# Attention block on one core: keys and queries made separately, scores as 64x64 products

## Chip, cores and metric

One core of a Trainium2 chip. The metric is the device time of one execution in microseconds (us), lower is better. Given are three runs of the kernel before and one profiled execution of it.

## What is computed

4096 tokens of 128 features, in 64 sequences of 64. Cross attention with 16 heads of 64, then a routed feed-forward block with 8 experts:

```
q, k, v = layernorm(x) @ Wq, ctx @ Wk, ctx @ Wv            (16 heads of 64)
x = x + softmax(q @ k.T / 8) @ v @ Wo
z = rms_norm(layernorm(x)) * scale;  e = argmin_e |z - centroid_e|^2
x = x + layernorm(x) + (a * silu(g)) @ down_w[e],   a, g = split(z @ up_w[e])
```

All arithmetic is fp32. Large products are made as three products of rounded (fp32r) high and low parts.

## The kernel before

Each engine's program is written out by hand with semaphores. Tokens go in 32 tiles of 128 (two sequences each), four tiles to a group. One step of a tile s of group g does the scores of tile s, the attended values (`attend`) of tile s-1, the output projection of tile s-2, and a quarter of the keys of group g+1 with the values of tile s+1. Group 0 and group 7 are written out apart (in group 7 there is no next group), groups 1 to 6 are a loop of three turns of two groups.

**The fold.** Since q.k = ln(x) Wq_h (Wk_h)^T ctx, the prologue multiplies the two weights of each head once (`fold`, L549 to L557) to 16 matrices of 128x128, splits them into high and low parts (`parts`) and then forms one folded key per head, `keys` (L570): three 128x128 by 128x512 products into one PSUM bank. `scores` (L583) multiplies the turned layer norm `xT` (128x64 stationary) with the folded keys of eight heads (128x512 moving), four products, each of two instructions. The two score banks are S_BANK[0] and [1], one for each sequence of the tile.

**TensorE's order in a step** (L716 to L762): scores(s); first head of the next keys; turn of the probabilities of s-1, half 0 (`turn_probs`, L592); projection of s-2 (`project`, L618); turn, half 1; second head; values of s+1, half 0 and 1 (`context_values`, L576); attend(s-1) (L607), 32 products of 64x64 as 64 instructions; for t=1 the turn of the next x (`turn_x`, L564), for t=2 that of the normed rows (`turn_normed`, L626); third head; for t=2 the routing dots (L633), third/fourth head. Ranks (L640) stand between the two values at t=3. Keys and values share the two banks KV_BANK[0] and [1] in turn.

**The other engines.** ScalarE (L827 to L977) copies every bank out of PSUM: four heads, two values, two turned halves, two attended banks in a step, besides the exponentials (`exps`, L851). VectorE (L979 on) does maximum and subtraction (`less_top`, L1002), sums (`sum_up`, L1010), the residual (L1015), the statistics of the next x at t=0 (`measure_x`, L996), those of the new rows at t=1 (`measure_x2`, L1024), the choice of the expert at t=3 (L1040) and the places (L1058). GpSimd multiplies by the inverse sums (`normalise`, L479) and does the row norms (L428 to L445) and the scatter (L496).

The feed-forward phase after the last tile (from about 404 us) is not touched.

## Time and profile before

| | us |
|---|---|
| median of 3 runs | 496.5 (493.99 to 497.26) |
| profiled execution, device time | 493.32 |
| its span, first to last instruction | 491.6 |
| TensorE busy (products) | 436.8, 89% of the span |
| ScalarE busy | 277.6, 56% |
| VectorE busy | 246.0, 50% |
| GpSimd busy | 242.5, 49% |
| granted TensorE clock, mean | 0.971 |

The profiled execution is 1.7 us longer than its span, and 3.2 us shorter than the median. The end of a product is modelled in the trace, so the start of one row to the start of the next is the better measure of what a piece takes on TensorE.

### The profile page before, as it was taken

What the parts mean: (1) busy time and instruction counts of PE and PEld (TensorE: products, weight loads), DVE (VectorE), ACT (ScalarE), POOL (GpSimd) and SP (SyncE); (2) the same over time, 40 slices, a digit from 0 to 9 for tenths busy, and PEclk for the clock granted to TensorE, in tenths of its full rate; (3) what the DMA queues carried; (4) which work ended last, traced back from release to release, by engine and by line L of the source; (5) the groups of instructions that cost most, each with busy time, mean ns of one, the idle gap of its engine ahead of it and who ended that gap; (6) DMA issues with size and microseconds to landing.
All of it is one profiled execution on the core that took longest, in us unless ns stands there. A gap on an engine that the chain in (4) does not pass through costs nothing.

```text
span 491.6 us, 12281 instructions
## 1 busy us (share of the span) xinstructions
PE 436.8 (89%) x4299; PEld 313.1 (64%) x4300; DVE 246.0 (50%) x699; ACT 277.6 (56%) x573; POOL 242.5 (49%) x277
## 2 busy tenths in 40 slices
PE   3999999999998999999989999999987727999990
PEld 3846667666665776667657666767666413888870
DVE  2254445364635654654555365636748461554550
ACT  3857656675575667566756665575764121555540
POOL 1532224726454463448245736554375430677773
PEclk9999999999999999999999999999998958999996
DMA  9800100001001101100010001000000033444410
GB/s 253 276 23 24 44 1 23 23 23 46 23 24 48 39 5 43 45 23 23 23 47 23 23 23 45 24 23 33 13 2 24 23 122 90 120 118 116 118 56 0
DMA packets 24689, 25.47 MB, mean 52 GB/s; under 512 B 2707, under 2 KB 20245, under 8 KB 24640
## 3 DMA queue, kind: packets, MB, share of 16 engines
q1 hardware_dynamic: 20160, 17.20, 12.4%
q0 software_dynamic: 2864, 6.50, 3.7%
q10 hardware_dynamic: 1616, 1.06, 0.7%
q8 instruction: 38, 0.62, 0.5%
q14 instruction: 11, 0.09, 0.1%
HBM read 17.19 MB, written 8.08 MB: 51 GB/s over the span
## 4 chain that ended last, share of the span: by engine, by line
PE 78%; ACT 6%; DVE 4%; issue 4%; DMA 3%; POOL 2%; SPq 1%; POOLq 0%; DVEq 0%
PE bank L572 17%; PE bank L587 11%; PE bank L623 11%; PE bank L580 10%; PE bank L613 7%; PE bank L818 7%; PE bank L597 5%; PE bank L802 4%; ACT kp L845 2%; PE bank L636 2%; ACT attended L863 2%; PE bank L809 2%; DMA values<-wq_t 1%; ACT xnT L883 1%; PE bank L567 1%
## 5 line engine op out<-in xcount | busy, mean ns | idle before, releaser
L482 POOL TENSOR_TENSOR soft<-soft,inv 128x1024 f32<-128x1024 f32 x32 | 60.9, 1904 | 123.0 <-DVE inv L1013 123.0
L845 ACT COPY kp<-bank 128x512 f32<-128x512 f32 x128 | 74.5, 591 | 73.4 <-PE bank L572 69.1
L572 PE MATMUL bank<-rounded,parts 128*128 128x512 f32 x384 | 113.7, 419 | 0.0
L1006 DVE TENSOR_REDUCE top<-bank 128x8 f32<-128x512 f32 x64 | 43.9, 685 | 132.2 <-PE bank L587 132.2
L572 PEld LDWEIGHTS bank<-rounded,parts 128*128 128x128 f32 x384 | 65.6, 190 | 33.6 <-issue 22.9
L587 PE MATMUL bank<-kp,xT 128*64 128x512 f32 x256 | 62.0, 605 | 9.6 <-issue 4.8
L623 PE MATMUL bank<-wo_sb,attended 128*128 128x128 f32 x512 | 63.7, 278 | 0.2 <-ACT attended L863 0.2
L623 PEld LDWEIGHTS bank<-wo_sb,attended 128*128 128x128 f32 x512 | 61.0, 195 | 0.7 <-ACT attended L863 0.7
L580 PE MATMUL bank<-rounded 128*128 128x512 f32 x192 | 57.3, 412 | 1.4 <-ACT kp L845 1.1
L858 ACT COPY turned<-bank 128x512 f32<-128x512 f32 x64 | 37.6, 587 | 24.1 <-PE bank L597 24.1
L536 POOL DMA_INDIRECT out<-kp,numbers x40 | 39.9, 998 | 13.1 <-POOL spare_p L297 12.9
L1007 DVE TENSOR_TENSOR soft<-bank,top 128x512 f32<-128x512 f32 x64 | 44.2, 691 | 2.2
L849 ACT COPY values<-bank 128x512 f32<-128x512 f32 x64 | 37.6, 587 | 13.2 <-PE bank L580 9.6
L863 ACT COPY attended<-bank 128x512 f32<-128x512 f32 x64 | 34.4, 589 | 18.3 <-PE bank L613 18.3
L580 PEld LDWEIGHTS bank<-rounded 128*128 128x128 f32 x192 | 33.6, 188 | 17.3 <-ACT kp L845 10.6
L597 PE MATMUL bank<-ident,soft 128*128 128x128 f32 x256 | 39.2, 276 | 3.0 <-issue 2.2
L587 PEld LDWEIGHTS bank<-kp,xT 128*64 128x64 f32 x256 | 15.6, 136 | 39.1 <-issue 37.1
L613 PEld LDWEIGHTS bank<-turned,values 64*64 64x64 f32 x2048 | 32.8, 134 | 11.7 <-issue 10.8
L1012 DVE TENSOR_REDUCE total<-soft 128x16 f32<-128x1024 f32 x32 | 38.7, 1211 | 2.8 <-ACT soft L854 2.8
L501 POOL DMA_INDIRECT sorted_rows<-rows,place_u x32 | 34.0, 1062 | 10.7 <-issue 10.7
L613 PE MATMUL bank<-turned,values 64*64 64x64 f32 x2048 | 37.2, 221 | 0.7 <-ACT turned L858 0.7
L597 PEld LDWEIGHTS bank<-ident,soft 128*128 128x128 f32 x256 | 30.9, 142 | 10.2 <-issue 4.0
(149 smaller groups left out, 580.3 us busy)
## 6 DMA issues: line engine op xcount, KB each, us to landing
kp<-sorted_rows SPq DMA_DIRECT2D x40, 130.0 KB, 2.1
ctxT<-ctx_t SPq DMA_DIRECT2D x9, 256.0 KB, 2.9
xres<-x SPq DMA_DIRECT2D x8, 256.0 KB, 2.8
xin<-x SPq DMA_DIRECT2D x8, 256.0 KB, 3.4
upw<-up_w SPq DMA_DIRECT2D x1, 2048.0 KB, 11.7
out<-kp,numbers POOLq DMA_INDIRECT x40, 2.4
sorted_rows<-pad_row ACTq DMA_DIRECT2D x4, 130.0 KB, 3.1
sorted_rows<-pad_row SPq DMA_DIRECT2D x4, 130.0 KB, 3.7
```

The source lines that it names most:

```text
L482: nc.gpsimd.tensor_tensor(rows_of, rows_of, inv[:, b2].unsqueeze(2).to_broadcast([P, HEADS, SEQ]), ALU.mult).then_inc(normed, 1)
L536: pool.indirect_dma_start(out=out, out_offset=bass.IndirectOffsetOnAxis(ap=numbers[:, k + n:k + n + 1], axis=0), in_=fout[:, k + n, :], in ...
L572: last = mm(bank[:, :], a[:, h, :], c[:, par], start=(n == 0), stop=(n == 2))
L580: last = mm(KV_BANK[half][:, :], c[:, par, at], w[:, half], start=(n == 0), stop=(n == 2))
L587: last = mm(S_BANK[b][p * SEQ:(p + 1) * SEQ, :], xT[:, par, at], kp[:, par, p:HEADS:2, at], start=True, stop=True, skip_group_check=True)
L597: last = nc.tensor.transpose(T_BANK[:, j * P:(j + 1) * P], soft[:, b2, 4 * half + j].rearrange("p b k -> p (b k)"), ident[:])
L613: last = mm(O_BANK[b][p * HD:(p + 1) * HD, j * SEQ:(j + 1) * SEQ], values[r, slot, h * HD:(h + 1) * HD], turned[r, b2, h * SEQ:(h + 1) * SEQ],
L623: last = mm(Y_BANK[:, 0:D], attended[:, b2, j, :], wo_sb[:, j, :], start=(j == 0), stop=(j == PAIRS - 1))
L845: copy(kp[:, par, h, :], bank[:]).then_inc(kp_out, 1)
L863: copy(attended[:, b2, :, b * SEQ:(b + 1) * SEQ], O_BANK[b][:].rearrange("p (j q) -> p j q", q=SEQ)).then_inc(o_out, 1)
L1006: seq.then(v.tensor_reduce(top[:, b], bank, AX_X, ALU.max))
L1007: v.tensor_tensor(soft[:, b2, :, b, :], bank, top[:, b].unsqueeze(2).to_broadcast([P, PAIRS, SEQ]), ALU.subtract).then_inc(shifted, 1)
```

## The change

The weights are not folded. `Wk` and `Wq` come in untransposed, in four pieces of 128x512, are rounded by ScalarE and rested by VectorE, and give 16 "units" of 128 rows: units 0 to 7 are the keys of two heads each, from the context; units 8 to 15 the queries of two heads each, from the turned x, which is now itself split into high and low parts (`x_hi`, `x_lo`). A unit costs what a head of keys cost: three 128x128 by 128x512 products. A score is then a product over 64 rows: 32 products of 64x64 a tile, as 64 instructions. The score banks now hold even and odd heads, and `scores_ready` comes once a tile. In each step VectorE copies the unit of place 3 and half 1 of the values, and ScalarE the rest. KV_BANK[0] takes unit 0, unit 2 and values(0) in turn, KV_BANK[1] unit 1, unit 3 and values(1); each waits for the copy of what was in the bank, and values(1) so waits for VectorE's copy of unit 3. In the prologue the weights' rounding and rests alternate with the copies of the first units, and the turn of x stands behind unit 7; unit 8 waits for x_hi and x_lo. On VectorE the rest of x (`turned_x_rest`) stands behind `measure_x2` at t=1. In the last group the projection of tile 30 stands ahead of the turns of tile 31. The order of the step is new; the last product of values(1) is preceded by the waits of both attend(s-1) and scores(s+1), so that these two run one behind the other.

```diff
+            def weights(n, src):
+                r = slice(n * WEIGHT_PIECE, (n + 1) * WEIGHT_PIECE)
+                of = slice((n % 2) * WEIGHT_PIECE, (n % 2 + 1) * WEIGHT_PIECE)
+                sp.dma_start(qk_raw[:, r], src[:, of]).then_inc(weights_in[n], 16)
+
             sp.dma_start(ctxT[:, 0, :], ctxt_v[0]).then_inc(ctx0_in, 16)
-            sp.dma_start(wqT, wq_t.rearrange("(c p) d -> p c d", p=P)).then_inc(qk_weights_in, 16)
-            sp.dma_start(xres[:, 0], x_v[0]).then_inc(xres_in, 16)
+            weights(0, wk)
+            weights(1, wk)
+            weights(2, wq)
+            weights(3, wq)
...
-            def keys(h, par, bank):
-                for n, (a, c) in enumerate(((a_hi, c_hi), (a_hi, c_lo), (a_lo, c_hi))):
-                    last = mm(bank[:, :], a[:, h, :], c[:, par], start=(n == 0), stop=(n == 2))
-                last.then_inc(kp_ready, 1)
+            def unit(u, par, bank):
+
+                at = slice(u * P, (u + 1) * P)
+                hi, lo = (c_hi[:, par], c_lo[:, par]) if u < UNITS // 2 else (x_hi[:], x_lo[:])
+                for n, (w, c) in enumerate(((w_hi, hi), (w_hi, lo), (w_lo, hi))):
+                    last = mm(bank[:, :], w[:, at], c, start=(n == 0), stop=(n == 2))
+                last.then_inc(unit_ready, 1)
 
             def context_values(t, par, half, then=None):
...
             def scores(t, par):
-                for b in range(2):
-                    at = slice(t * P + b * SEQ, t * P + (b + 1) * SEQ)
-                    for p in range(2):
-                        last = mm(S_BANK[b][p * SEQ:(p + 1) * SEQ, :], xT[:, par, at], kp[:, par, p:HEADS:2, at],
-                                  start=True, stop=True, skip_group_check=True)
-                    last.then_inc(scores_ready, 1)
+                for i in range(HEADS // 4):
+                    for b in range(2):
+                        at = slice(t * P + b * SEQ, t * P + (b + 1) * SEQ)
+                        for odd in range(2):
+                            r = slice(odd * HD, (odd + 1) * HD)
+                            for c in range(2):
+                                last = mm(S_BANK[odd][c * SEQ:(c + 1) * SEQ, (2 * i + b) * SEQ:(2 * i + b + 1) * SEQ],
+                                          qk[r, par, PAIRS + 2 * i + c, at], qk[r, par, 2 * i + c, at],
+                                          start=True, stop=True, skip_group_check=True)
+                last.then_inc(scores_ready, 1)
 
...
+            def scores_waits(s, g, t):
+                pe.wait_ge(shifted, 2 * s)
+                if t == 0:
+                    pe.wait_ge(unit_act_out, ON_ACT * (g + 1))
+                    pe.wait_ge(unit_dve_out, ON_DVE * (g + 1))
...
+                    def after_waits():
+                        if follows:
+                            attend_waits(s - 1)
+                        if has_next or t < TPG - 1:
+                            scores_waits(s + 1, g + (t + 1) // TPG, (t + 1) % TPG)
+
+                    scores(t, par)
+                    if has_next:
+                        if t == 0:
                             pe.wait_ge(c_hi_out, g + 2)
                             pe.wait_ge(c_lo_out, g + 1)
-                    if t == 2 and has_next:
-                        pe.wait_ge(xT_out, g + 2)
-                    if t == 3 and has_prev:
-                        pe.wait_ge(dots_taken, g)
-                    if follows:
-                        pe.wait_ge(shifted, 2 * s)
-                    scores(t, par)
-                    if has_next:
-                        next_head(0)
+                        if t == 2:
+                            pe.wait_ge(x_hi_out, g + 2)
+                            pe.wait_ge(x_lo_out, g + 2)
+                        next_unit(0)
                     if follows:
                         turn_probs(s - 1, (t + 1) % 2, 0)
+                    if has_next:
+                        next_unit(1)
                     if valued:
-                        project(s - 2, t % 2)
+                        project(s - 2, t % 2, 0)
+                    if has_next:
+                        next_unit(2)
+                    if valued:
+                        project(s - 2, t % 2, 1)
                     if follows:
                         turn_probs(s - 1, (t + 1) % 2, 1)
-                    if has_next:
-                        next_head(1)
-                    if has_next or t < TPG - 1:
-                        next_values(0)
-                    if t == 3 and has_prev:
-                        pe.wait_ge(shifted, 2 * s + 1)
-                        ranks(g - 1)
-
-                    if has_next or t < TPG - 1:
-                        next_values(1)
-                    else:
-                        attend_waits(s - 1)
-                    if follows:
-                        attend(s - 1, (t + 3) % TPG, (t + 1) % 2)
                     if t == 1 and has_next:
                         pe.wait_ge(shifted, 2 * s + 1)
                         turn_x(g + 1)
                     if t == 2 and has_prev:
                         pe.wait_ge(shifted, 2 * s + 1)
                         turn_normed(g - 1, 1 - par)
+                    if t < TPG - 1 or has_next:
+                        next_values(0)
                     if has_next:
-                        next_head(2)
+                        next_unit(3)
                     if t == 2 and has_prev:
                         pe.wait_ge(shifted, 2 * s + 2)
                         dots(g - 1)
                     if t == 3 and has_prev:
+                        pe.wait_ge(shifted, 2 * s + 1)
+                        ranks(g - 1)
+                    if t == 1 and has_next:
+                        pe.wait_ge(x_hi_out, g + 2)
+                        pe.wait_ge(x_lo_out, g + 2)
+                    if t == 2 and has_prev:
+                        pe.wait_ge(dots_taken, g)
+                    if t == 3 and has_prev:
                         pe.wait_ge(ranks_taken, g)
-                    if has_next:
-                        next_head(3)
+                    if t < TPG - 1 or has_next:
+                        next_values(1, after_waits)
+                    else:
+                        after_waits()
+                    if follows:
+                        attend(s - 1, (t + 3) % TPG, (t + 1) % 2)
 
...
             def group(g, par, has_prev, has_next):
                 for t in range(TPG):
                     s = TPG * g + t
                     follows = t >= 1 or has_prev
+                    valued = t >= 2 or has_prev
 
                     def head(place):
                         if has_next:
-                            keys_out(g + 1, HEADS_PER_STEP * t + place, 1 - par, KV_BANK[place % 2])
-
+                            unit_out(g + 1, UNITS_PER_STEP * t + place, 1 - par, KV_BANK[place % 2])
+
+                    if valued:
+                        attended_out(s - 2, t % 2)
+                    head(0)
+                    if follows:
+                        probs_out(s - 1, (t + 1) % 2, 0)
                     if t == 3 and has_next:
 
                         sc.wait_ge(ctxT_in, 16 * (g + 2))
                         sc.wait_ge(v_ready, 8 * (g + 1))
                         context_rounded(g + 2, par)
-                    head(0)
-                    if follows:
-                        probs_out(s - 1, (t + 1) % 2, 0)
+                    if t == 3 and has_prev:
+                        square_rows(g - 1, 1 - par, (2, 3))
+                    head(1)
                     exps(s, t % 2)
+                    head(2)
                     if follows:
                         probs_out(s - 1, (t + 1) % 2, 1)
-                    head(1)
+                    if t == 1 and has_next:
+                        turned_x(g + 1)
                     if has_next or t < TPG - 1:
-                        values_out(s + 1, (t + 1) % TPG, 0)
+                        if t == 2 and has_prev:
+                            normed_out(g - 1)
+                        values_out(s + 1, (t + 1) % TPG)
+                    if t == 2 and has_prev:
+                        square_rows(g - 1, 1 - par, (0, 1))
+                        take_dots(g - 1)
                     if t == 3 and has_prev:
                         take_ranks(g - 1)
-                    if has_next or t < TPG - 1:
-                        values_out(s + 1, (t + 1) % TPG, 1)
-                    if follows:
-                        attended_out(s - 1, (t + 1) % 2)
-                    if t == 1 and has_next:
-                        turned_x(g + 1, 1 - par)
-                    if t == 2 and has_prev:
-                        normed_out(g - 1)
-                        square_rows(g - 1, 1 - par)
-                    head(2)
-                    if t == 2 and has_prev:
-                        take_dots(g - 1)
-                    head(3)
...
                         add_norms(g - 1)
                         choose(g - 1)
+                    sum_up(s, t % 2)
                     if t >= 2:
                         add_residual(s - 2, g, t - 2, par)
                     elif has_prev:
                         add_residual(s - 2, g - 1, t + 2, 1 - par)
-                    sum_up(s, t % 2)
                     if t == 1 and has_prev:
                         measure_x2(g - 1, 1 - par)
+                    if t == 1 and has_next:
+                        turned_x_rest(g + 1)
+                    if has_next:
+                        unit_out(g + 1, UNITS_PER_STEP * t + 3, 1 - par, KV_BANK[1])
+                    if has_next or t < TPG - 1:
+                        values_out(s + 1, (t + 1) % TPG)
                     if t == 3 and has_prev:
                         places(g - 1, 1 - par)
```

## Rows read from the trace of the kernel before

**Rows 1.** Windows view, loop of the attention phase: busy by engine, granted clock, DMA share
```profile
60.00:345.00 285.00, 272.81 (x2974) 191.72 (x2973) 149.50 (x392) 180.35 (x353) 145.47 (x133) 1.00 0.09 28
```

**Rows 2.** Timeline, TensorE products, group 3: start, us, what, idle before
```profile
203.06 1.94 PE L587 MATMUL bank<-kp,xT 128*64 128x512 f32 x8 [0.95 <-ACT kp L845]
...
213.52 1.94 PE L587 MATMUL bank<-kp,xT 128*64 128x512 f32 x8
215.39 0.97 PE L572 MATMUL bank<-rounded,parts 128*128 128x512 f32 x3
216.19 0.60 PE L597 MATMUL bank<-ident,soft 128*128 128x128 f32 x4
216.63 1.95 PE L623 MATMUL bank<-wo_sb,attended 128*128 128x128 f32 x16
...
218.77 0.96 PE L572 MATMUL bank<-rounded,parts 128*128 128x512 f32 x3
219.57 1.80 PE L580 MATMUL bank<-rounded 128*128 128x512 f32 x6
221.31 1.16 PE L613 MATMUL bank<-turned,values 64*64 64x64 f32 x64
222.40 0.66 PE L567 MATMUL bank<-ident,xln 128*128 128x128 f32 x4
222.81 1.65 PE L572 MATMUL bank<-rounded,parts 128*128 128x512 f32 x6
224.38 1.94 PE L587 MATMUL bank<-kp,xT 128*64 128x512 f32 x8
...
249.70 1.94 PE L587 MATMUL bank<-kp,xT 128*64 128x512 f32 x8 [2.33 <-issue]
```

**Rows 3.** Timeline, the other engines in the step of t=1
```profile
214.65 0.69 DVE L1006 TENSOR_REDUCE top<-bank 128x8 f32<-128x512 f32 x1 [4.70 <-PE bank L587]
...
217.42 1.06 ACT L854 ACTIVATE soft<-soft 128x1024 f32<-128x1024 f32 x1
...
218.82 1.21 DVE L1012 TENSOR_REDUCE total<-soft 128x16 f32<-128x1024 f32 x1
...
219.77 0.59 ACT L845 COPY kp<-bank 128x512 f32<-128x512 f32 x1
...
220.24 0.81 DVE L986 BATCH_NORM_STATS2 stats<-x 128x6 f32<-128x128 f32 x4
220.40 1.90 POOL L482 TENSOR_TENSOR soft<-soft,inv 128x1024 f32<-128x1024 f32 x1 [5.25 <-DVE inv L1013]
...
221.50 0.83 DVE L1029 TENSOR_SCALAR spread<-mv 128x4 f32<-128x4 f32 x1
...
222.78 0.17 DVE L1033 TENSOR_SCALAR spread<-var_inv 128x4 f32<-128x4 f32 x1
```

**Rows 4.** Windows view, one stretch near the end of the attention phase
```profile
374.50:377.90 3.40, 3.30 (x16) 3.33 (x17) 2.56 (x5) 0.59 (x1) 2.83 (x2) 0.50 0.02 5
```

**Rows 5.** Timeline, TensorE products in that stretch
```profile
374.60 1.09 PE L597 MATMUL bank<-ident,soft 128*128 128x128 f32 x4 [2.23 <-issue]
375.48 3.11 PE L623 MATMUL bank<-wo_sb,attended 128*128 128x128 f32 x16
```

**Rows 6.** Timeline, VectorE beside GpSimd's work
```profile
199.23 1.30 DVE L1060 TENSOR_TENSOR place<-rank,region_of 128x32 f32<-128x32 f32 x1 [0.73 <-ACT rank L879]
...
225.81 1.04 POOL L434 TENSOR_TENSOR xl<-xl,root 128x512 f32<-128x512 f32 x1
...
226.24 0.69 DVE L1007 TENSOR_TENSOR soft<-bank,top 128x512 f32<-128x512 f32 x1
```

**Rows 7.** Timeline, TensorE products of the prologue
```profile
7.87 4.01 PE L555 MATMUL bank<-values 64*128 64x128 f32 x32 [7.87 <-DMA values<-wq_t]
11.81 10.45 PE L572 MATMUL bank<-rounded,parts 128*128 128x512 f32 x42
...
25.64 1.94 PE L587 MATMUL bank<-kp,xT 128*64 128x512 f32 x8
```

More of the change, by code:

```diff
@@ L93, in xattn_ffn @@
         xln = sb("xln", [P, TPG, D])
-        xT = sb("xT", [P, 2, GT])
+        x_hi = sb("x_hi", [P, GT], F32R)
+        x_lo = sb("x_lo", [P, GT], F32R)
         rounded = sb("rounded", [P, 8, GT], F32R)
@@ L184, in xattn_ffn @@
         fout = from_room([FB, D])
-        qk_weights_in = sem("qk_weights_in")
+        weights_in = [sem(f"weights{n}_in") for n in range(WEIGHT_PIECES)]
         v_weights_in = sem("v_weights_in")
@@ L595, in turn_probs @@
                     pe.wait_ge(pt_out, 2 * s + half)
-                for j in range(4):
-                    last = nc.tensor.transpose(T_BANK[:, j * P:(j + 1) * P],
-                                               soft[:, b2, 4 * half + j].rearrange("p b k -> p (b k)"), ident[:])
+                for i in range(HEADS // 4):
+                    last = nc.tensor.transpose(T_BANK[:, i * P:(i + 1) * P],
+                                               soft[:, b2, half, 2 * i:2 * i + 2].rearrange("p b k -> p (b k)"),
+                                               ident[:])
                 last.then_inc(pt_ready, 1)
@@ L613, in attend, with project @@
                             last = mm(O_BANK[b][p * HD:(p + 1) * HD, j * SEQ:(j + 1) * SEQ],
-                                      values[r, slot, h * HD:(h + 1) * HD], turned[r, b2, h * SEQ:(h + 1) * SEQ],
+                                      values[r, slot, h * HD:(h + 1) * HD], turned[r, b2, p, j * SEQ:(j + 1) * SEQ],
                                       start=True, stop=True, skip_group_check=True)
                 last.then_inc(o_ready, 1)
-            def project(s, b2):
-                pe.wait_ge(o_out, 2 * s + 2)
-                if not (isinstance(s, int) and s == 0):
-                    pe.wait_ge(x2_done, s)
-                for j in range(PAIRS):
+            def project(s, b2, half):
+                if half == 0:
+                    pe.wait_ge(o_out, 2 * s + 2)
+                    if not (isinstance(s, int) and s == 0):
+                        pe.wait_ge(x2_done, s)
+                for j in range(4 * half, 4 * half + 4):
                     last = mm(Y_BANK[:, 0:D], attended[:, b2, j, :], wo_sb[:, j, :],
-                              start=(j == 0), stop=(j == PAIRS - 1))
-                last.then_inc(y_ready, 1)
+                              start=(j == 0), stop=(j == PAIRS - 1), skip_group_check=True)
+                if half:
+                    last.then_inc(y_ready, 1)
             def turn_normed(g, par):
@@ L868, in take_dots, with square_rows @@
                 copy(dot[:], S_BANK[1][:, 0:TPG * EXPERTS]).then_inc(dots_taken, 1)
-            def square_rows(g, par):
+            def square_rows(g, par, tiles):
                 sc.wait_ge(xn_done, g + 1)
-                for t in range(TPG):
+                for t in tiles:
                     nc.scalar.activation(square[:, t, :], rows[:, par, t, 0:D], ACT.Square,
@@ L954, in _ @@
             normed_out(last)
-            square_rows(last, last % 2)
+            square_rows(last, last % 2, range(TPG))
             take_dots(last)
```

235 lines of the change are left out of this document (130 added, 105 removed).

## The prediction, made before the changed kernel was run

> **What bounds the kernel now.** I read the windows view first, over the loop of the attention phase: TensorE's products are busy 272.8 of 285.0 us at a granted clock of 1.00, while ScalarE has 180, VectorE 150 and GpSimd 145 [rows 1]. So TensorE is the bound there, and the reader should see that nothing else comes near. Then I read its timeline through one step, start to start, since the busy figure counts the drain of a product as well [rows 2]. The step of t=1 goes from 213.52 to 224.38, 10.86 us: scores 1.87; one head of keys 0.80; a turn of four 0.44; projection and second turn 2.14 (216.63 to 218.77); a second head 0.80; six value products 1.74; attend 1.09; turn of x 0.41; two heads 1.57. The step of t=0 is 10.46 (203.06 to 213.52). Those of t=2 and t=3 together, with one seam of the loop, take 25.32 (224.38 to 249.70); the dots and their copy, the ranks and some 1.4 us of seam are in them. Last, I read the other engines within the step for the chain that starts at the scores [rows 3].
>
> **What goes from TensorE.** The scores take 1.87 and the 64 small instructions of attend 1.09 [rows 2]. I split that 1.09 into 0.94 for their own rate and 0.15 for the passage to the next wide product; the split is an estimate, and at worst the pair costs 2.18. The new scores have the form and number of attend and stand right behind it, so attend and scores together take 0.94 + 1.09 = 2.03, against 1.09 + 1.87 = 2.96. One passage less on either side also takes some 0.1 each from the keys behind the old scores (0.80 for three, where two heads in a row take 1.57 and so the second 0.70 without its passage). About 1.1 us a step of TensorE's work goes, 35 us over 32 steps. That the small products could starve for instructions I exclude within a tenth: attend runs its 64 at an even rate already. The 16 units cost what the 16 heads did, 0.70 each, or 0.80 behind a passage.
>
> **What comes back: the bank behind unit 3.** KV_BANK[1] takes unit 3 and right behind it values(1), with no product between them at t=0 and t=1. Before, a head's copy had the other half of the values to hide behind: it starts at 219.77 and takes 0.59, and only some 0.4 of the wait is seen in the 1.74 of the six value products (2 x 0.70 would be 1.40) [rows 2, 3]. Now VectorE must make the copy after the product has ended. A VectorE operation of 128x512 out of PSUM takes 0.69 [rows 3, 6]; a plain copy is not in the trace, and I bound it by ScalarE's 0.59 below and 1.30 above (the longest held VectorE row, [rows 6]); I take 0.69. With the 0.16 by which a head's last product outlasts its slot (0.97 busy, 0.80 to the next row) and two hand-overs of 0.05 (an estimate), TensorE stands for 0.95.
>
> I work out the step on a clock T that starts with the scores. Scores end and pass at 1.09; unit 0 1.89; turn 2.33; unit 1 3.03; half the projection (a half of 1.79) 3.93; unit 2 4.63; the other half 5.52; turn 5.96; values(0) 6.66; unit 3 7.36. VectorE's chain [rows 3]: first maximum at 1.19, four operations to 3.94 (214.65 to the exponential at 217.42 is 2.77); exponentials to 5.03; sums from 5.06 to 6.27, inverse to 6.56 and normalise on GpSimd from 6.64 (the sum's end at 220.03 to 220.40 now).
>
> - t=0: measure_x stands ahead of sum_up and ends it at about 6.95; VectorE is free when unit 3 ends at 7.55. Copy to 8.29, values(1) from 8.33 (0.89 with a cold start and the passage), attend 0.94: 10.16, against 10.46. Gain 0.3.
> - t=1: this is where VectorE is late. From 6.56: residual 0.3; statistics from 6.9, 1.26 to the spread (220.24 to 221.50); the spread stands until GpSimd's normalise has ended, as now (normalise 6.64 to 8.54; now 220.40 to 222.30, and the 0.83 of the spread ends at 222.33), then 0.62 to 9.2 (222.33 to 222.95); the rest of x 0.69 to 9.9; the copy of unit 3 to 10.6. TensorE was ready at 7.8 (with the turn of x). It idles from its last product's end at 8.0 to 10.65, 2.6 us. Then 0.89 + 0.94: 12.5, against 10.86. Loss 1.6.
> - t=2: turn of the normed rows 0.44, unit 3 at 7.8, dots 0.9. ScalarE must first copy the normed rows and the values and square two tiles (to 8.6), then take the dots at 9.0 to 9.2. Values(1) from 9.25: step 11.1.
> - t=3: context rounding and two squares (1.2 together) push head(1) to 4.5 and the exponentials to 5.1, the copy of unit 2 to 6.75, so values(0) starts 0.8 late; unit 3 ends at 8.5, copy to 9.2: step 11.1. With the seam of 1.4, t=2 and t=3 take 23.6 against 25.32. Gain 1.7, most of it because the four squares no longer stand together ahead of take_dots.
>
> A group of the loop gives 0.3 - 1.6 + 1.7 = 0.4 of gain, six of them 2.4. Nearly all of the 4.6 that TensorE loses in work per group turns into waits for copies. What covers each: t=0 has 0.6 of room on VectorE before it would be late, t=2 and t=3 have the routing work.
>
> **Group 0** has no attend at t=0 and no measure_x2 at t=1. Values(0) waits there for unit 2's copy, which ScalarE makes only after the exponentials (5.62): steps 9.0, 10.1, 10.2 and 11.5 against 8.1, 10.0, 10.5 and 11.5. Loss 0.7.
>
> **Last group.** No units, so TensorE's work of a step falls to some 6.2, but scores to normalised probabilities takes 8.5, which bounds it. At t=2 the turn of the normed rows now stands ahead of the values, so TensorE waits for GpSimd with all of them, then attend, still to do: 2.4 later; the projection of tile 30 no longer fills the wait for tile 31. Gains of about 3, losses of about 4: I take +1.2, from -3 to +5, an estimate by the durations above.
>
> **Prologue.** The folds begin at 7.87, when the weights have come, and the keys at 11.81; the scores at 25.64 [rows 7]. Without folds the first unit needs a quarter of the weights, a rounding and a rest (0.6 + 0.7): it starts at about 6.8, but at the low clock, 1.3 each for four; turn of x after unit 7 at 14.8; then turn, x_hi, x_lo (0.4 + 0.6 + 0.7 + hand-overs) stop TensorE for 1.6 before unit 8; eight units 5.7, values and the copy of unit 15 2.0: scores at 23.7 (between 22.6 and 25.6). Gain 1.9.
>
> **The clock.** An idle TensorE of 2.23 us (before 374.60) was followed by a granted clock of 0.50 until 377.9 [rows 4, 5]; the 0.95 before 203.06 was not [rows 1, 2]. In that stretch four turns took 0.88 to the next row instead of 0.44, and the projection 3.11 instead of 1.95. The new idle of 2.6 us at t=1 comes once in each of six groups. It can bring the fall in none or in all; I take four, since it is longer than the idle that did. A fall costs about 1.5 (0.4 + 1.2 by the rows just named): +6.0, between 0 and 9.6.
>
> **Sum.** -1.9 + 0.7 - 2.4 + 1.2 + 6.0 = +3.6. Against the profiled 493.3 that is 496.9. The profiled execution lies 3.2 under the median of the runs, so the forecast on that scale is 496.5 + 3.6 = 500.1, +0.7%. About 1% (5 us) is what a measurement of this kernel can tell from no change, so the forecast is "same", leaning to slower.
>
> **A rule weighed.** The rows first: while normalise ran, the spread took 0.83 where its like behind it took 0.17 [rows 3], and an addition of 32 elements 1.30; the subtraction that reads PSUM took its plain 0.69 beside GpSimd's work [rows 6]. The Trainium skill (GPSIMD Engine Reference, Specifications) says that GpSimd's SBUF interfaces are shared with VectorE and that instructions in a two-port mode or with two SBUF inputs contend. The Trainium skill (VectorE: DVE Perf Modes, Why PSUM operands drop a tier) has a PSUM operand exclude the two-port mode. By these the new copies, which read PSUM, are not held, and the time would be the sum's; were they held, it would be rival B's.
>
> **Rivals.**
> A, the clock stays up. All else as above: -2.4, 494.1. For it: TensorE is dense on both sides of the idle. Against it: rows 4 and 5.
> B, slower: the copies on VectorE are held by GpSimd. A copy that reads one bank is another form than the subtraction in rows 6. It decides from where the copy overlaps normalise: at t=0 (7.6 against 6.95 to 8.9) 1.3 more, at t=3 (8.5 against 8.3 to 10.2) 1.7, at t=1 (root_x2 until 10.9) 1.0: 4.0 a group, 28 in all, with longer idle and more falls (+4): 532. Against it: the row at 226.24.
> C, slower, the same mechanism as the forecast but wider: VectorE's chain at t=1 or the seam makes idle that drops the clock in every group and twice at some, 14 us of falls instead of 6: 508.
> D, faster: the stalls are overestimated, because VectorE or ScalarE gets ahead over the steps and half of TensorE's 35 us stays: about 480. Against it: unit 3 and values(1) need the same bank, whatever the rest does.
> E, the change does not do what it says: if small scores cost what the wide ones did, there is no gain to set against the stalls: about 528. Against it: attend's own row.
>
> **Chances.** Forecast 0.38, A 0.20, B 0.05, C 0.20, D 0.15, E 0.02. The range runs from 486 to 511, which takes in A and C and part of D; forecast and A together have 491 to 504. Faster by over 1%: D and a part of A, 0.20. Slower by over 1%: B, C, E and a part of the forecast, 0.35. Within 1%: 0.45.
>
> **What the profile after would show.** Scores of x64 right behind attend, the pair at about 2.1 us. At t=0 a TensorE idle of 0.8 to 1.0 before the values, released by VectorE's copy; at t=1 one of 2.6, with measure_x2 and the rest of x on VectorE ahead of that copy; at t=2 one released by the dots' copy. Steps of about 10.2, 12.5, 11.1 and 11.1 to 12.5. Scores of tile 0 at about 23.7. Granted clock under 1.00 in the loop. I am wrong if the t=1 idle is under 1.5 or over 4, if the copies on VectorE take over 0.9, or if the loop's windows all show 1.00 (then it is A).

## The result, and the profile after

The changed kernel takes 511.32 us (median of 5 runs, 510.04 to 516.03) against 495.2 (493.99 to 497.26) for the kernel before on the same chip: 1.034 times as long, with a 95% interval of 1.031 to 1.037. The forecast was 500.1, with a range from 486 to 511, so the result lies just above it. The profiled execution is the longest of the five (516.03, span 514.3), so the sums below, against the 491.6 of before, explain 22.7 us where the medians differ by 16.1. Ratios leave out runs over 1.5% above the fastest of their kernel, which concerns a_unroll alone (502.54, the run of its trace, and 506.88).

The page of the kernel after: busy time by engine, the granted clock, and TensorE's waits by what ended them (from the groups: busy, mean ns of one | idle before).

```profile
PE 422.2 (82%) x6057; PEld 347.2 (68%) x6060; DVE 287.4 (56%) x767; ACT 241.6 (47%) x505; POOL 241.6 (47%) x277
PEclk9999999999997979999979899899967767999997
q8 instruction: 51, 0.84, 0.7%
L590 PE MATMUL bank<-rounded 128*128 128x512 f32 x192 | 63.8, 443 | 33.5 <-DVE qk L1059 27.3
L600 PE MATMUL bank<-qk 64*64 64x64 f32 x2048 | 41.5, 234 | 11.8 <-issue 11.8
L1063 DVE COPY values<-bank 128x512 f32<-128x512 f32 x32 | 22.1, 691 | 40.9 <-PE bank L590 40.9
```

TensorE is busy 14.6 us less than before, half clock included, and is idle 92 us in place of 55. The largest part, 27.3 of the 33.5 us ahead of the value products, is the wait for VectorE's copy of unit 3 that the prediction put at the centre.

The windows view, in its order: PE, PEld, DVE, ACT, POOL busy, the granted clock, DMA share, GB/s. The first line answers to [rows 1]; then two stretches of half clock and one behind the same idle without it, and the last group and what follows.

```profile
60.00:345.00 285.00, 247.66 (x4186) 208.94 (x4185) 170.93 (x422) 144.62 (x285) 138.77 (x127) 0.95 0.09 28
159.20:165.90 6.70, 5.40 (x74) 4.72 (x75) 3.28 (x8) 1.17 (x2) 3.12 (x4) 0.50 0.25 84
183.10:189.80 6.70, 6.23 (x134) 5.17 (x135) 1.97 (x4) 1.07 (x2) 6.20 (x6) 0.50 0.01 2
226.00:233.00 7.00, 4.46 (x46) 3.44 (x48) 5.21 (x19) 2.49 (x5) 4.30 (x3) 1.00 0.01 2
353.80:384.00 30.20, 24.18 (x502) 20.98 (x495) 17.57 (x42) 15.32 (x27) 17.64 (x17) 0.84 0.06 20
384.00:426.00 42.00, 25.30 (x315) 19.56 (x310) 25.79 (x83) 11.40 (x29) 15.86 (x16) 0.70 0.14 45
```

The steps of the loop, TensorE's timeline (start, us, what, idle before and its releaser); the rows answer to [rows 2].

```profile
160.50 1.99 PE L600 MATMUL bank<-qk 64*64 64x64 f32 x64 [3.62 <-issue]
...
171.25 0.96 PE L590 MATMUL bank<-rounded 128*128 128x512 f32 x3 [0.78 <-DVE qk L1059]
...
183.57 1.65 PE L590 MATMUL bank<-rounded 128*128 128x512 f32 x3 [2.54 <-DVE qk L1059]
185.14 1.99 PE L635 MATMUL bank<-turned,values 64*64 64x64 f32 x64
186.91 1.93 PE L600 MATMUL bank<-qk 64*64 64x64 f32 x64
...
197.27 0.97 PE L590 MATMUL bank<-rounded 128*128 128x512 f32 x3 [0.35 <-ACT dot L906]
...
199.15 0.87 PE L600 MATMUL bank<-qk 64*64 64x64 f32 x45
201.23 0.56 PE L600 MATMUL bank<-qk 64*64 64x64 f32 x19 [1.22 <-issue]
...
211.20 1.11 PE L600 MATMUL bank<-qk 64*64 64x64 f32 x64
...
220.36 1.16 PE L635 MATMUL bank<-turned,values 64*64 64x64 f32 x64
221.34 1.11 PE L600 MATMUL bank<-qk 64*64 64x64 f32 x64
222.38 0.96 PE L582 MATMUL bank<-rounded,parts 128*128 128x512 f32 x3
```

In group 4, at full clock throughout, the steps (start of scores to start of scores) of t=0, 1 and 2 are 10.14, 12.32 and 10.92; the t=3 that neither a seam nor a stall lengthens is 10.62 (last group of the loop). The idles of 0.78 (171.25), 2.54 (183.57) and 0.35 (197.27) are where they were forecast. The reader should see three things more. The seam of the loop (160.50) has 3.62 of idle where before had 2.33 [rows 2], and the scores behind it run at half clock, 1.99 for what takes 1.11. The t=1 idle is followed by half clock here (185.14: attend 1.99 in place of 1.16). And at t=3 the scores stop in the middle, with no releaser in the trace, for 1.22.

The end of the attention phase and the prologue, TensorE's timeline again (the second fence answers to [rows 7]), and the windows view of the prologue's first products.

```profile
376.47 1.09 PE L654 MATMUL bank<-ident,rows 128*128 128x128 f32 x4 [4.25 <-POOL rows L460]
377.21 1.63 PE L590 MATMUL bank<-rounded 128*128 128x512 f32 x3
...
382.20 1.99 PE L635 MATMUL bank<-turned,values 64*64 64x64 f32 x64
383.96 1.33 PE L600 MATMUL bank<-qk 64*64 64x64 f32 x64
```

```profile
7.59 8.03 PE L582 MATMUL bank<-rounded,parts 128*128 128x512 f32 x24 [7.59 <-DVE parts L1072]
...
17.65 0.47 PE L582 MATMUL bank<-x_hi,parts 128*128 128x512 f32 x1 [0.79 <-DVE x_lo L1067]
```

```profile
7.60:12.40 4.80, 4.80 (x11) 3.76 (x12) 2.42 (x12) 2.79 (x5) 2.69 (x3) 1.00 1.12 327
```

TensorE stands 4.25 for GpSimd's rows with the values and attend still to do, and the work behind it is at half clock: the step of t=2 there takes 16.26 (367.70 to 383.96) in place of 11.23. The last group before, from its first scores to the scores of tile 31:

```profile
339.98 1.94 PE L587 MATMUL bank<-kp,xT 128*64 128x512 f32 x8 [0.68 <-ACT kp L845]
...
365.54 1.94 PE L587 MATMUL bank<-kp,xT 128*64 128x512 f32 x8 [0.28 <-ACT dot L868]
```

The first eight units take 8.03, eleven products in 4.8, though the granted clock of that window is 1.00.

Where the 22.7 went, from the starts of the scores in both traces (each part rounded by itself; together they make 22.9):

| stretch | forecast | measured |
|---|---|---|
| to the scores of tile 0 (25.64, now 25.22) | -1.9 | -0.4 |
| group 0 | +0.7 | +0.5 |
| loop: six groups' own steps (44.97 each, now 44.00) | -2.4 | -5.8 |
| loop: seams and stops in the scores (4.3, now 11.5) | 0 | +7.2 |
| loop: falls of the clock | +6.0 | +12.5 |
| last group to the scores of tile 31 (25.56, now 30.20) | +1.2, with the line below | +4.6 |
| from there to the end (126.1, now 130.3) | | +4.3 |

The falls: behind the t=1 idle of four groups, steps 1 and 2 are together 1.52, 2.79, 1.39 and 1.54 over their clean length, 7.2 in all; behind both seams the step of t=0 is 2.48 and 2.74 over, 5.2. The seams and stalls: the t=3 steps are 12.10, 14.32, 12.06, 14.36, 11.76 and 10.62; before, all t=3 steps together are 4.3 over six of 11.20. Group 0's sum came near the forecast by luck: its steps were forecast at 9.0, 10.1, 10.2 and 11.5 and took 8.92, 9.95, 11.58 (with a stop of 1.14 in the scores) and 10.14.

### The profile page after: what moved, and what is told of

It reads as the page before. It is cut to its first block, busy times and chain, and to the rows that moved or that the text cites. A ratio compares the mean times of both kernels' runs of the same rounds, so it can differ in the third digit from the quotient of the medians.

```text
span 514.3 us, 15794 instructions
## 1 busy us (share of the span) xinstructions
PE 422.2 (82%) x6057; PEld 347.2 (68%) x6060; DVE 287.4 (56%) x767; ACT 241.6 (47%) x505; POOL 241.6 (47%) x277
## 4 chain that ended last, share of the span: by engine, by line
PE 60%; DVE 19%; issue 7%; ACT 5%; DMA 3%; POOL 2%; SPq 1%; DVEq 0%; ACTq 0%; POOLq 0%
PE bank L582 13%; PE bank L590 9%; PE bank L635 8%; PE bank L600 7%; PE bank L857 6%; PE bank L646 6%; PE bank L841 4%; DVE total L1054 3%; DVE qk L1059 3%; PE bank L611 3%; DVE top L1048 3%; DVE soft L1049 2%; ACT soft L892 2%; PE bank L848 2%; PE bank L660 1%
## 5 line engine op out<-in xcount | busy, mean ns | idle before, releaser
L590 PE MATMUL bank<-rounded 128*128 128x512 f32 x192 | 63.8, 443 | 33.5 <-DVE qk L1059 27.3
L883 ACT COPY qk<-bank 128x512 f32<-128x512 f32 x96 | 55.9, 583 | 53.5 <-PE bank L582 51.7
L646 PEld LDWEIGHTS bank<-wo_sb,attended 128*128 128x128 f32 x512 | 68.8, 199 | 6.8 <-ACT attended L901 1.6
L582 PE MATMUL bank<-rounded,parts 128*128 128x512 f32 x192 | 62.3, 444 | 7.6 <-DVE parts L1072 7.6
L582 PE MATMUL bank<-x_hi,parts 128*128 128x512 f32 x128 | 53.6, 427 | 0.8 <-DVE x_lo L1067 0.8
L1054 DVE TENSOR_REDUCE total<-soft 128x16 f32<-128x1024 f32 x32 | 38.9, 1217 | 22.7 <-ACT soft L892 22.7
L600 PE MATMUL bank<-qk 64*64 64x64 f32 x2048 | 41.5, 234 | 11.8 <-issue 11.8
L600 PEld LDWEIGHTS bank<-qk 64*64 64x64 f32 x2048 | 38.0, 149 | 13.3 <-issue 13.3
L552 POOL DMA_INDIRECT out<-qk,numbers x40 | 39.8, 996 | 13.2 <-POOL spare_p L306 13.0
L582 PEld LDWEIGHTS bank<-rounded,parts 128*128 128x128 f32 x192 | 36.1, 206 | 14.3 <-issue 7.2
L1063 DVE COPY values<-bank 128x512 f32<-128x512 f32 x32 | 22.1, 691 | 40.9 <-PE bank L590 40.9
L892 ACT ACTIVATE soft<-soft 128x1024 f32<-128x1024 f32 x32 | 34.0, 1062 | 10.0 <-DVE soft L1049 9.9
```

The lines of the kernel that those rows point to most:

```text
L582: last = mm(bank[:, :], w[:, at], c, start=(n == 0), stop=(n == 2))
L590: last = mm(KV_BANK[half][:, :], c[:, par, at], w[:, half], start=(n == 0), stop=(n == 2))
L600: last = mm(S_BANK[odd][c * SEQ:(c + 1) * SEQ, (2 * i + b) * SEQ:(2 * i + b + 1) * SEQ], qk[r, par, PAIRS + 2 * i + c, at], qk[r, par, 2 * ...
L646: last = mm(Y_BANK[:, 0:D], attended[:, b2, j, :], wo_sb[:, j, :], start=(j == 0), stop=(j == PAIRS - 1), skip_group_check=True)
L883: copy(qk[:, par, u, :], bank[:]).then_inc(unit_act_out, 1)
L892: nc.scalar.activation(row, row, ACT.Exp, scale=SCORE_SCALE).then_inc(exp_done, 1)
```

## The experiments

Theory: the wait for unit 3's copy is right, and the miss is what it sets off, that is half clock behind the idle, the loop's seam and instruction stalls, and the last group. Rival: the longer time comes from the waits for copies themselves, which are longer than I sized them, and the clock costs little. Each kernel was timed against the kernel before on the same chip (medians 494.5 to 495.2). The half-clock stretches named are read from the windows and timelines of each trace.

**1. The idle alone, in the kernel before** (b_idle), **and the same with products in it** (b_idle_fill). Ten bf16 products, whose result isn't used, fill the idle.

```diff
+                    if t == 1 and has_prev and has_next:
+                        pe.wait_ge(spread2_done, g)
                     if has_next or t < TPG - 1:
                         next_values(1)
```

```diff
+                        pe.wait_ge(o_out, 2 * (s - 1))
+                        for _ in range(10):
+                            mm(O_BANK[0][:, :], ones_b[:], awake[:], start=True, stop=True)
```

> The kernel before with one wait more: at t=1 in the six groups of the loop TensorE waits for the end of measure_x2 ahead of the second values. By its trace that is an idle of 2.5 us. If idle costs only itself: 6 x 2.5 = 15, 510. If it brings the granted clock down as in the changed kernel (four of six, 1.8 each): 7 us more, 517, and the windows of the loop show 0.5 in stretches.

> The same wait with ten 128x512 bf16 products put ahead of it, which end before the wait does. Same schedule, no idle. Clock theory: 510, that is 7 us under b_idle and 15 over the kernel before. Rival (the clock falls for another reason): equal to b_idle.

Measured: 515.93 (511.36 to 518.45), ratio 1.043 (1.036 to 1.051), and 509.32 (509.15 to 514.08), ratio 1.033 (1.027 to 1.039). In the profiled run of b_idle the idle is 2.65, six times, and t=1 takes 13.53 in place of 10.86. It is not followed by half clock once: behind it attend takes its 1.16 and the granted clock is 1.00 (first window). The clock falls at the two seams instead (second window), which cost nothing of the kind before:

```profile
184.85 0.95 PE L580 MATMUL bank<-rounded 128*128 128x512 f32 x3 [2.65 <-DVE spread L1035]
185.74 1.16 PE L613 MATMUL bank<-turned,values 64*64 64x64 f32 x64
```

```profile
185.00:189.00 4.00, 4.00 (x79) 2.98 (x81) 0.00 (x0) 2.62 (x6) 3.58 (x4) 1.00 0.00 0
163.20:166.50 3.30, 3.30 (x8) 0.76 (x8) 1.27 (x2) 0.00 (x0) 2.17 (x3) 0.50 0.25 86
```

So the step costs 2.67 each, 16.0 in all. What is left of b_idle's time moves with the mean clock of the run (518.4 at 0.953, 511.4 at 0.969), and the median with the fill, which keeps the wait, is 6.6 lower. Where those 6.6 lie is not shown: of the 4.2 between the two profiled runs (513.53 and 509.37) only 1.0 is in the loop and 2.6 behind the last scores. That the clock is a cost of its own is seen in a step: t=0 takes 12.1 behind each seam where it takes 10.46 at full clock. The length of an idle alone does not say where it falls.

**2. The fill in the kernel after** (a_fill), ahead of values(1) at t=1: the same three lines behind unit 3.

> The changed kernel with ten 128x512 bf16 products (2.1 us at the full clock) put in the 2.54 us idle of t=1, into the attended bank, whose copy is out by then. Clock theory: the four falls of the granted clock behind t=1 go (they cost 1.5, 2.8, 1.4 and 1.5 in the profile), the two behind the loop's seams stay: 7 us faster than the changed kernel, 504. Rival (the falls have another cause, or a fall costs nothing because the engines wait for each other anyway): 511, the same. Steps of t=1 stay at 12.3.

Measured: 507.79 (506.93 to 514.31), ratio 1.027 (1.024 to 1.030). That is 3.5 less than after, where 7 was expected. The half clock behind t=1 is gone in all groups, that behind the seams is not, and TensorE now stops more often in the scores: the t=3 steps with the seams are 15.7 and 15.3 in place of 14.3, and four t=1 steps take 13.3 to 13.7 at full clock, each with a stop of 0.7 to 1.1 in its scores. The fill pays for the clock and spends about half of it there.

**3. VectorE's order at t=1** (a_order).

```diff
-                    if t == 1 and has_prev:
-                        measure_x2(g - 1, 1 - par)
                     if t == 1 and has_next:
                         turned_x_rest(g + 1)
                     if has_next:
                         unit_out(g + 1, UNITS_PER_STEP * t + 3, 1 - par, KV_BANK[1])
+                    if t == 1 and has_prev:
+                        measure_x2(g - 1, 1 - par)
```

> The changed kernel with VectorE's measure_x2 moved behind the rest of x and the copy of unit 3 at t=1. Theory: the t=1 idle shrinks from 2.54 to about 0.9, the step from 12.32 to 10.7 (1.6 in each of six groups, 9.6), and the four falls behind it (7) go: 495. Rival (the delay only moves: less_top of t=2 is late instead, by the 2.3 us of measure_x2): t=2 grows by over 1 us and the kernel stays at 505 or above.

Measured: 502.01 (500.46 to 502.07), ratio 1.014 (1.011 to 1.017). The step of t=1 falls to 10.56, its fall of the clock with it; t=2 grows from 10.92 to 11.7 to 12.1, because the row norms, and TensorE's turn of them, now start later (at 231.88 the turn waits 0.62 for GpSimd's rows). The median is 9.3 less, of the 16, with this order alone. About 5 of what I had expected is given back one step later.

**4. The banks strictly in turn** (a_alt), **and both** (a_alt_order). Values(0) goes to KV_BANK[1] and unit 3 to KV_BANK[0], so values(1) waits for ScalarE's copy of values(0), which unit 3's product runs beside, and no longer for VectorE's copy of unit 3. Values(0) no longer waits for the copy of unit 2 either.

```diff
-                        unit(UNITS_PER_STEP * t + place, 1 - par, KV_BANK[place % 2])
+                        unit(UNITS_PER_STEP * t + place, 1 - par, KV_BANK[1 if place == 1 else 0])
...
+                        bank = KV_BANK[1 if has_next else half]
```

> The changed kernel with the two banks taken strictly in turn: values(0) goes to KV_BANK[1] and unit 3 to KV_BANK[0], so that a product always stands between a bank's copy and its next use. Theory (the stall behind unit 3 is the bank's, 0.8 a step): t=0 from 10.14 to 9.4; t=1 still waits for x_lo behind measure_x2, 11.6 instead of 12.32; t=2 is held by the dots' copy as before, 10.9; t=3 from 10.6 to 10.2. 11 us in six groups and some falls fewer: 499. Rival (ScalarE and VectorE are the bound, not the bank): steps unchanged, 511.

> Both edits: banks in turn, and measure_x2 behind the rest of x and the copy of unit 3. Theory: t=1 at 9.9, t=0 at 9.4, t=2 at 11.3, t=3 at 10.2: 41 a group against 44.0 clean, and no idle over 1.5 but at the seams: 487, which is faster than the kernel before (495). Rival (the work of VectorE bounds the group): 500, no better than the order alone.

Measured: 490.84 (487.46 to 494.67), ratio 0.990 (0.985 to 0.994), and 486.51 (484.71 to 487.13), ratio 0.984 (0.981 to 0.987). With the banks alone, t=0 falls from 10.14 to 9.33 and t=3 from 10.6 to 10.03. Of the t=1 idle some 1.7 to 2.1 stays, now for the rest of x, which the order of experiment 3 takes down to 0.2 or less, while t=2 grows from 10.92 to 12.4 (the rows again, 1.33):

```profile
123.27 0.69 DVE L1070 TENSOR_TENSOR x_lo<-bank,x_hi 128x512 fp32r<-128x512 f32 x1
...
124.06 0.93 PE L591 MATMUL bank<-rounded 128*128 128x512 f32 x3 [1.71 <-DVE x_lo L1070]
```

This answers the question of the change. TensorE's saving of 1.1 a step is real; banks used twice in a row hid it, and with that undone the changed kernel is 1% under the kernel before. I had expected 499 of a_alt, and 8 less came. In the profiled run group 0 alone gives 5.2 (its steps fall from 40.6 to 35.4: values(0), which at 39.73 stood 0.82 for ScalarE's copy of unit 2, waits no longer, and the stop in the scores is gone), which I had left out, and the loop 16.3. The mean clock is no higher than in the kernel after (0.928 against 0.924), and five stretches of half clock stand in the loop in place of six.

**5. The loop written out,** in the kernel after (a_unroll) and in the kernel before (b_unroll), on all engines.

```diff
-            with eng.Fori(0, LOOPS) as i:
+            for i in range(LOOPS):
```

> The changed kernel with the loop's six groups written out, on all engines. Theory (the seams cost 3.7 each over the other steps of t=3, and 2.6 each in a fall of the clock): 12 us less, 499. If the stalls of 1.2 in the middle of the scores come from the supply of instructions, they stay or grow in number. Rival (the seam is not the loop's): 511.

> The kernel before with the loop written out. Its seams cost 1.4 over the other steps of t=3 and bring no fall: 2 x 1.4 to 2 x 2.4, so 490 to 492. Rival (writing out costs as much in the supply of instructions as the branch does): 494 or above.

Measured: 497.93 (three runs, 494.68 to 498.39), ratio 1.004 (1.000 to 1.008), and 488.26 (487.15 to 489.4), ratio 0.986 (0.983 to 0.989). Every t=3 of a_unroll from group 2 on takes 10.56, with no idle at a seam; every t=3 of b_unroll takes 11.2. Of the waits of the scores without a releaser little is left (the waits view: sum, times, longest; first a_unroll, then the kernel after), and one of them, in a_unroll's timeline:

```profile
PE bank L600 <- issue: 2.7, 3, 1.2
```

```profile
PE bank L600 <- issue: 11.8, 6, 3.6
```

```profile
157.75 1.11 PE L600 MATMUL bank<-qk 64*64 64x64 f32 x63
160.02 0.27 PE L600 MATMUL bank<-qk 64*64 64x64 f32 x1 [1.17 <-issue]
```

So the loop costs the kernel after 13.4 and the kernel before 7.0: of the 16.1 between them some 6 come with the loop, which the change did not touch. In the profiled runs groups 1 to 6 shrink by 13.7 and 4.2. By the expectation above, the stops in the scores would stay or grow in number if they came from the supply of instructions; they went from four to three. Falls of the clock behind t=1 stay in a_unroll, at 134, 223, 271 and 315, and one at 31 in group 0 is new.

**6. The last group's order** (a_last). At t=2 of the last group the turn of the normed rows and the dots stand behind attend, as before.

```diff
-                    if t == 2 and has_prev:
+                    if t == 2 and has_prev and has_next:
                         pe.wait_ge(shifted, 2 * s + 1)
                         turn_normed(g - 1, 1 - par)
...
                         attend(s - 1, (t + 3) % TPG, (t + 1) % 2)
+                    if t == 2 and not has_next:
+                        pe.wait_ge(shifted, 2 * s + 2)
+                        turn_normed(g - 1, 1 - par)
+                        dots(g - 1)
+                        pe.wait_ge(dots_taken, g)
```

> The kernel after, with one thing put back as it was before, in the last group alone: at t=2 the turn of the normed rows, the dots and the wait for their copy stand behind attend, not ahead of the values. Theory (the last group's +4.6 is GpSimd's rows, for which TensorE stands 4.25 with six value products and attend still to do): from the first scores of the last group to its last 30.2 becomes 25.7 (24.5 to 27), the half clock of 374 to 384 goes, and 511.3 becomes 506.5; if the half clock that follows at 391 to 429 came from that idle too, another 2 to 4 less, about 504. Rival (the path through the last tile is set by VectorE and GpSimd, and TensorE's order is covered): under 1.5 less, 510.

Measured: 502.39 (499.72 to 505.34), ratio 1.014 (1.009 to 1.019), 8.9 less than after, where 5 to 7 was expected. TensorE's timeline of this kernel:

```profile
372.29 1.16 PE L635 MATMUL bank<-turned,values 64*64 64x64 f32 x64
373.58 0.63 PE L654 MATMUL bank<-ident,rows 128*128 128x128 f32 x4
...
376.22 1.16 PE L600 MATMUL bank<-qk 64*64 64x64 f32 x64 [0.28 <-ACT dot L911]
```

The last group takes 25.38 to the scores of tile 31 (350.84 to 376.22) in place of 30.20, and from there to the end 127.4 in place of 130.3. The half clock of 374 to 384 is gone, and a later one is shorter. The turn with its wait, put ahead of work that doesn't need it, cost 4.8 where it stood and 2.9 behind it. The loop, which the edit does not touch, is 2.7 shorter in this run, so 7.7 is what the edit shows.

**7. Products ahead of the first unit** (a_warm): eleven, whose result isn't used.

```diff
+            pe.wait_ge(consts_made, 1)
+            for _ in range(11):
+                mm(O_BANK[0][:, :], ones_b[:], awake[:], start=True, stop=True)
             pe.wait_ge(c_hi_out, 1)
```

> The kernel after with 11 bf16 products of 128x512, whose result isn't used, from about 2.8 us on, ahead of the first unit. Theory (the prologue's missing 1.5 of gain is the first 24 unit products at 0.43 each in place of 0.23, with the granted clock at 1.00 in the rows): first units at about 0.25 a product, unit 7 done about 13.5 in place of 15.4, x turned as soon as GpSimd has it (13.2), scores of tile 0 at about 23.4 in place of 25.2, 509.5. Rival (the rounding and rests of the weights and the copies pace the first units): the products get short with idle between them, scores of tile 0 still after 24.8, and no change in the time, 511.

Measured: 505.93 (501.86 to 508.98), ratio 1.021 (1.013 to 1.029). TensorE's timeline:

```profile
7.33 5.93 PE L582 MATMUL bank<-rounded,parts 128*128 128x512 f32 x24
...
15.31 0.47 PE L582 MATMUL bank<-x_hi,parts 128*128 128x512 f32 x1 [0.67 <-DVE x_lo L1070]
```

The first 24 unit products take 5.93 in place of 8.03, and the scores of tile 0 start at 22.88 in place of 25.22: 2.3 less, where 1.8 was expected. The granted clock reads 1.00 over these products in both runs. The median fell by 5.4; in the profiled run the loop was also 4.6 shorter, with other falls of the clock, so I put down to the edit only the 2.3. The stops in the scores also moved: none is left at t=3, and two of 0.8 stand at t=1 of groups 2 and 6.

**8. All of it** (a_three: experiments 3, 4 and 5; a_all: with 6 and 7 as well).

> The kernel after with the three edits of before together: banks strictly in turn, measure_x2 behind the rest of x and the copy of unit 3, the loop written out. Theory (what is left in the loop after the first two is the seam's 3 us each, the falls behind it and the instruction stalls in the scores): 486.5 less 2 x 3.1 of seams, less 2 to 4 of falls and some 2 of stalls: 475 (471 to 479). Rival (the fall at the seam comes from the chain at t=2 and t=3, not from the seam): 480 to 483.

> The same three edits with the last group's order at t=2 put back and the prologue's 11 products. Theory: the last group gives 4.5 and the prologue 1.8 also here: 469 (465 to 473). Rival (their gains are taken back by the chain of the last tile): under 2 less than the kernel with three edits.

Measured: 474.8 (473.77 to 475.42), ratio 0.959 (0.955 to 0.964), and 462.16 (461.46 to 463.5), ratio 0.935 (0.930 to 0.939). The windows view of the loop, a_three first, then a_all:

```profile
60.00:313.00 253.00, 238.10 (x4206) 199.96 (x4206) 172.29 (x432) 148.13 (x294) 138.00 (x128) 1.00 0.10 31
```

```profile
60.00:308.00 248.00, 235.33 (x4081) 197.70 (x4084) 171.37 (x431) 146.91 (x292) 138.53 (x127) 1.00 0.10 31
```

The granted clock is 1.00 through the loop, and a group takes 41.5 (9.32, 9.86, 12.26, 10.08), 3.5 less than the 44.97 of before. The one idle of size that is left stands at t=2, a smaller copy of the last group's fault:

```profile
173.19 0.63 PE L655 MATMUL bank<-ident,rows 128*128 128x128 f32 x4 [1.22 <-POOL rows L460]
```

a_all came out 7 under what I expected of it, since the last group and the prologue gave 12.6 together in place of 6.3.

## Why the prediction was wrong, and where it was right

- **The sign of the whole and the main step.** The wait behind unit 3 was right in place and size: idles of 0.78, 2.54 and 0.35 (forecast 0.95, 2.6 and one by the dots' copy), released as said, by copies of 0.69 on VectorE (0.69). The clean steps of t=0, 1 and 2 are 10.14, 12.32 and 10.92 (10.16, 12.5, 11.1). Attend and scores together take 2.02, from 220.36 to 222.38 (2.03). Only t=3 was clearly too dear, 10.62 (11.1). The loop's own steps so gained 5.8, not 2.4.
- **Failed: "that the small products could starve for instructions I exclude within a tenth".** I took attend's even rate for proof, but one run of 64 short products is not two on end. The scores stop in the middle for 0.9 to 1.3 at t=3 of the odd groups, and the seams rose from 1.7 to 3.7 each. I had carried over the seam as a constant, and at 1.4, where 25.32 less two clean steps of 12.46 and 11.20 gives 1.7. These are +7.2, and experiment 5 shows that most of it comes with the loop. That the engine waits for instructions is not shown: the stops have no releaser, no instruction packet stands between 199.15 and 201.30, where the stop at t=3 of group 3 lies, and eleven products added in the prologue moved the stops to other steps (experiment 7). Why the seam grew is argued, not shown: the branch stands behind the last attend, and 64 products of 0.016 cover less of it than the third and fourth head did.
- **Mis-sized: falls of the clock, 6.0, measured 12.5.** The four falls at t=1 were right in number (7.2 for 6.0). The two behind the seams, 5.2, were in rival C's words only ("or the seam"), and no term of the sum had them. C's 508 was the nearest case. The count of four was luck: its reason was that the idle is longer than one that brought a fall, but the rows already had a seam of 2.33 in a loop at 1.00 [rows 1, 2], and the 2.65 of b_idle brought none.
- **Mis-sized: last group, +1.2, measured +8.9 with all behind it.** I had the mechanism (the turn ahead of the values, 2.4 later) but at half its size, and set against it gains of 3 that did not come: t=2 takes 5.0 more (16.26), t=0 and t=1 together 0.4 less. Experiment 6 gives 7.7 of the +8.9 back. I also priced no clock there, where the idle of 4.25 was longer than any in the loop.
- **Mis-sized: prologue, -1.9, measured -0.4.** The eight units took what was forecast (7.9 from the first to the turn of x, forecast 8.0). But the first started at 7.59, not 6.8, unit 8 began 2.2 behind the start of the turn of x (17.65) where a stop of 1.6 was forecast, and the pieces of the forecast add up to 24.1 where it says 23.7. Experiment 7 gives 2.3 back.
- **Against rival D** I wrote that unit 3 and values(1) need the same bank "whatever the rest does". They need not: with the banks exchanged and VectorE's order changed (experiment 4) the time goes most of the way to D's 480. For the kernel as it stands the argument held.
- **The rule weighed.** The copies that read PSUM were not held by GpSimd: all 64 take 0.68 to 0.69, also the one at 218.71, which runs beside normalise (218.02, 1.90). So rival B was out. The Trainium skill (VectorE: DVE Perf Modes, Why PSUM operands drop a tier) has a PSUM operand exclude the two-port mode, in which contention with GpSimd was to be expected; the trace agrees.

Two places of the Trainium skill bear on what failed. A taken branch made TensorE idle 3.62 and the written-out loop took that away; the Trainium skill (Runtime: NRT & Kernel Launch, Instruction fetch mechanics) says that a taken branch whose target isn't held forces a fetch before work can go on, and that kernels prefer to be written out for it. The trace agrees as to the cost; the fetch itself is not seen in it. The same section has the passage from one block of a straight program to the next "mostly hidden"; a stop of 1.17 stands in the middle of the scores of a straight program here, but whether it is such a passage no run shows. And half clock came behind the t=1 idle where idles of 0.78, 2.54, 0.35 and 0.65 stand in one group, and not behind that of 2.65 in a kernel that is dense around it; the Trainium skill (TensorE: Matmul & The Clock Gate, A second HAM failure mode: psum-queue depth-cycling) tells of a kernel whose frequent small idles between groups of products let the clock go up and down. The trace of the kernel after agrees with that, but small idles are not enough: in a_order 0.78, 0.78, 0.35 and 0.65 stand in a group, and no fall comes but at the seams.

What stays open: which of the t=1 idles brings half clock, and what TensorE waits for when it stops in the scores. Four of six did in the profiled run, but others in a_unroll, and the median moves by some us with it.

## What to carry to other kernels

When TensorE's work shrinks, look at what was hidden behind it: price each bank that is now used twice in a row, each seam of a loop and each wait that stands ahead of work which doesn't need it, and try first to exchange the banks. An idle costs its own length and, in a kernel that has several, can cost more in clock; a chain of edits that each take an idle away gave 49 us here, from 511.3 to 462.2, though none alone gave over 21. A stretch that is written out apart (a last group, a prologue) wants its own order.

## What the runs showed of the hardware that I had not expected

- The same idle of TensorE, 2.54 to 2.65, was followed by a granted clock of 0.50 four times of six in one kernel and never in another; in that one the clock fell at seams of 2.3 where 2.4 had brought no fall before.
- The first 24 products of 128x512 took 8.03 with the granted clock of the window at 1.00, and 5.93 behind eleven other products, where it reads 1.00 too: the same granted clock stands over products of 0.33 and of 0.25.
- A run of short products stops for 0.6 to 1.6 with no releaser in the trace. The page has 51 packets of the instruction queue, 16 KB each, against 38 before, but none between 199.15 and 201.30, where one stop lies, so they are not shown to be its cause.
- Moving one wait of 4.25 out of the last group also shortened what follows by 2.9.
